# Attention and a routed expert layer on one core: experts in 7 single and 15 double blocks, the first layer turned in the double ones

### Which function is being tuned?

```python
B, S, H, F, E = (8, 128, 192, 768, 6); TOP_K = 2
xf = x.reshape(-1, h)
gate_scores = xf @ gate_w + gate_b
topk_scores, topk_idx = jax.lax.top_k(gate_scores, TOP_K)
topk_weights = jax.nn.softmax(topk_scores, axis=1)
hmid = jax.nn.gelu(jnp.einsum('nh,ehf->nef', xf, w1) + b1, approximate=False)
expert_out = jnp.einsum('nef,efh->neh', hmid, w2) + b2
sel = jnp.take_along_axis(expert_out, topk_idx[:, :, None], axis=1)
out = jnp.einsum('nk,nkh->nh', topk_weights, sel)
x = x + attention(layernorm_c(x)); t = tokens(x); t = t + ffn(layernorm_t(t))
```

### What does the change do?

The same 37 blocks are taken as 7 single blocks and 15 pairs of 256 rows with one expert each. Single blocks work as before, with the first layer in three pieces of 256 columns. For a pair, a DMA copies the expert's first-layer weights from their place in SBUF to the fixed tile `fix`, in three pieces; the matmuls then take weights from `fix` as the standing operand and the 256 rows as the moving one, so that the result has the hidden units on the partitions. In pairs the hidden layer is no longer transposed. Tiles of the attention part and of the expert stage share SBUF room.

```diff
-TABLE = 11
+TABLE = 18
+SING, PAIR = 7, 15
+PIECE = 3
+PW = F // PIECE
+WIDE = 2 * P
...
+            fix = late("fix", [P, PIECE, 4, PW], f32r)
+            xh, xl, xm, xe = (late(n, [P, WIDE], f32r) for n in ("xh", "xl", "xm", "xe"))
+            hTh, hTl = (late(n, [P, FT, WIDE], f32r) for n in ("hTh", "hTl"))
+            wide = late("wide", [P, FT, WIDE])
...
+            def load_weights(p):            # SyncE
+                e = sp.value_load(exp_i[0:1, bass.ds(p + SING, 1)], min_val=0, max_val=E - 1)
+                for q in range(PIECE):
+                    if not isinstance(p, int) or p >= 1:
+                        sp.wait_ge(p_wup, PIECE * p - (PIECE - 1 - q))
+                    sp.dma_start(fix[:, q, 0:3, :].rearrange("p s c -> p (s c)").bitcast(f32),
+                                 w1[:, bass.ds(e, 1), q, 0:3, :].rearrange("p a s c -> p (a s c)").bitcast(f32)).then_inc(s_fix[q], 16)
+                    sp.dma_start(fix[0:REST + 2, q, 3, :].bitcast(f32),
+                                 w1e[:, bass.ds(e, 1), q, :].rearrange("p a c -> p (a c)").bitcast(f32)).then_inc(s_fix[q], 16)
+            def load_pair(p):
+                sp.wait_ge(v_ring, SING + 2 * p)
+                at = sp.value_load(off_i[0:1, bass.ds(p + SING, 1)], min_val=0, max_val=PADROW)
+                for n in range(2):
+                    sp.dma_start(rowin[n][:, :], routed[bass.ds(at + n * P, P), :]).then_inc(s_rowin[n], 16)
...
+            with sp.Fori(2, PAIR - 1) as p:
+                load_weights(p)
+                load_pair(p + 1)
...
+            def wide_gelu(p, q):            # ScalarE
+                act.wait_ge(p_wup, PIECE * p + q + 1)
+                if not isinstance(p, int) or p >= 1:
+                    act.wait_ge(v_wlo, PIECE * p - (PIECE - 1 - q))
+                act.activation(wide[:, 2 * q:2 * q + 2, :], up_ps[:, q, :].rearrange("p (f t) -> p f t", f=2),
+                               ACT.Gelu).then_inc(a_wgelu, 1)
+            def wide_hi(p, q):
+                act.wait_ge(a_wgelu, PIECE * p + q + 1)
+                act.activation(hTh[:, 2 * q:2 * q + 2, :], wide[:, 2 * q:2 * q + 2, :], ACT.Copy).then_inc(a_whi, 1)
...
+            with act.Fori(1, PAIR) as p:
+                wide_low(p - 1)
+                for q in range(PIECE):
+                    wide_gelu(p, q)
+                    wide_hi(p, q)
+            wide_low(PAIR - 1)
...
+            def wide_high(p):               # VectorE
+                dve.wait_ge(p_bx, p + SING + 1)
...
+                first, rest = bank[0][:, 0:WIDE], bank[0][0:REST, WIDE:2 * WIDE]
+                dve.tensor_copy(xh[:, :], first)
                 dve.tensor_copy(xe[0:REST, :], rest)
                 dve.tensor_copy(xm[0:REST, :], rest).then_inc(v_bxh, 1)
+                for n in range(2):
+                    dve.tensor_copy(ring[:, bass.ds(2 * p + SING + n, 1)], rowin[n][:, C:C + 1].bitcast(i32)).then_inc(v_ring, 1)
+            def wide_rest(p):
...
+                dve.tensor_tensor(xl[:, :], first, xh[:, :].bitcast(f32), ALU.subtract)
                 dve.tensor_tensor(xm[REST:P, :], rest, xm[0:REST, :].bitcast(f32), ALU.subtract).then_inc(v_bx, 1)
+            def wide_lo(p, q):
+                dve.wait_ge(a_whi, PIECE * p + q + 1)
...
+                dve.tensor_tensor(hTl[:, 2 * q:2 * q + 2, :], wide[:, 2 * q:2 * q + 2, :],
+                                  hTh[:, 2 * q:2 * q + 2, :].bitcast(f32), ALU.subtract).then_inc(v_wlo, 1)
+            def wide_blk(p, more):
+                wide_out(p - 1)
+                for q in range(PIECE - 1):
+                    wide_lo(p, q)
+                if more:
+                    wide_high(p + 1)
+                wide_lo(p, PIECE - 1)
+                if more:
+                    wide_rest(p + 1)
...
+            def wide_up(p):                 # TensorE
+                pe.wait_ge(v_bx, p + SING + 1)
+                for q in range(PIECE):
+                    pe.wait_ge(s_fix[q], 32 * p + 32)
+                    if not isinstance(p, int) or p >= 1:
+                        pe.wait_ge(a_wgelu, PIECE * p - (PIECE - 1 - q))
...
+                    for f in range(2):
+                        for k, (part, of, rows) in enumerate(products):
+                            ins = mm(up_ps[:, q, f * WIDE:(f + 1) * WIDE], fix[0:rows, q, of, f * P:(f + 1) * P],
+                                     part[0:rows, :], start=k == 0, stop=k == len(products) - 1)
+                    ins.then_inc(p_wup, 1)
+            def wide_down(p):
...
+                pe.wait_ge(v_yrow, 2 * p + SING)
+                for f in range(FT):
+                    if f % 2 == 0:
+                        pe.wait_ge(v_wlo, PIECE * p + f // 2 + 1)
+                    at = e * (FT * 2 * C) + f * 2 * C
+                    for n in range(2):
+                        mm(bank_y(n)[:, 0:2 * C], hTh[:, f, n * P:(n + 1) * P], w2f[:, bass.ds(at, 2 * C)], start=f == 0,
+                           stop=False)
+                        ins = mm(bank_y(n)[:, 0:C], hTl[:, f, n * P:(n + 1) * P], w2f[:, bass.ds(at, C)], start=False,
+                                 stop=f == FT - 1)
...
+            with pe.Fori(0, PAIR - 2) as p:
+                wide_down(p)
+                wide_up(p + 1)
+                wide_rows(p + 2)
```

More of the change, by code:

```diff
@@ L97, in program @@
         places = sb("places", [P, 2 * NT + 1], i32)
[L98 to L101, removed]
         gb, lg = sb("gb", [P, EP]), sb("lg", [P, EP])
-        w1h, w1m, w1l = (sb(n, [P, E, F], f32r) for n in ("w1h", "w1m", "w1l"))
-        w1e = sb("w1e", [REST + 2, E, F], f32r)
+        w1 = sb("w1all", [P, E, PIECE, 4, PW], f32r)
+        w1h, w1l, w1m = (w1[:, :, :, n, :] for n in range(3))
@@ L106, in program @@
+        w1e = w1[0:REST + 2, :, :, 3, :]
         w2s = sb("w2s", [P, E * FT, 2 * C], f32r)
         b2all = sb("b2all", [P, E * C])
[L108 to L111, removed]
         ones = sb("ones", [P, P], bf16)
-        earlier = sb("earlier", [P, P], bf16)
         arena = sb("arena", [P, 4 * RC])
-        c_block = arena[0:1, 3 * RC:3 * RC + NBLK * E].rearrange("p (a b) -> p a b", a=NBLK)
@@ L128, in program @@
-        b1parts = [w1l[0:E, E - 1 - k, :] for k in range(2)]
-        xin = [sb("xin", [CH, 2, P]), arena[0:CH, RC:RC + 2 * P].rearrange("p (k n) -> p k n", k=2)]
-        xpad = sb("xpad", [P, ROW])
-        xn = xpad[:, 0:C]
[L133 to L137, removed]
+        c_block = arena[0:1, 3 * RC:3 * RC + NUNIT * E].rearrange("p (a b) -> p a b", a=NUNIT)
@@ new lines, in program, with early @@
+        c_upto = arena[0:1, 3 * RC + NUNIT * E:3 * RC + NUNIT * E + E * E].rearrange("p (a b) -> p a b", a=E)
+        c_row = arena[0:1, 3 * RC + (NUNIT + E) * E:3 * RC + (NUNIT + E) * E + NUNIT]
+        c_all = arena[0:1, 3 * RC:3 * RC + (NUNIT + E) * E + NUNIT]
+        ytok = sb("ytok", [P, NT, 2 * CG])
+        with ExitStack() as attention:
+            def early(name, shape, dt=f32):
+                return sb(name, shape, dt, attention)
+            wq, wk, wv = (early(n, [CH, 2, C]) for n in ("wq", "wk", "wv"))
+            wo = early("wo", [CH + 1, 2, 2 * CG])
+            gw = early("gw", [CH, 2, EP])
+            xg = early("xg", [CH, 2, CG])
+            raw1 = [early(f"raw1_{n}", [P, F]) for n in range(2)]
+            raw2 = [early(f"raw2_{n}", [P, FT // 2, C]) for n in range(2)]
+            bias = early("bias", [P, 2, NH, L], bf16)
+            eye = early("eye", [P, P], bf16)
+            earlier = early("earlier", [P, P], bf16)
+            xin0 = early("xin", [CH, 2, P])
+            xpad = early("xpad", [P, ROW])
+            xnT = early("xnT", [CH, 2, P])
+            qT = early("qT", [CH, 2, P])
+            kbd = early("kbd", [CH, 2, 2, 2, L])
+            vbd = [early(f"vbd{n}", [P, 2, NH // 2, 2, HD + 1]) for n in range(2)]
+            soft = early("soft", [P, 3 * NH * L])
+            oT = early("oT", [CH + 1, 2, P])
+            osb = early("osb", [P, C])
@@ new lines, in program, with late @@
+        with ExitStack() as experts_stage:
+            def late(name, shape, dt=f32):
+                return sb(name, shape, dt, experts_stage)
+            fix = late("fix", [P, PIECE, 4, PW], f32r)
+            xh, xl, xm, xe = (late(n, [P, WIDE], f32r) for n in ("xh", "xl", "xm", "xe"))
+            hTh, hTl = (late(n, [P, FT, WIDE], f32r) for n in ("hTh", "hTl"))
+            wide = late("wide", [P, FT, WIDE])
+            ylow = [late(f"ylow{n}", [P, C]) for n in range(2)]
+        with ExitStack() as end:
+            z = [sb(f"z{n}", [P, C], f32, end)[:, :] for n in range(4)]
+            apart = [sb(f"apart{n}", [P, C], f32, end)[:, :] for n in range(len(APART))]
+            oc_more = [sb(f"oc{n}", [CH, 2, 2 * P], f32, end) for n in range(4)]
@@ L138, in program @@
+        sb("stages", [P, STAGES])
+        hid = wide[:, 0:3, :].rearrange("p a b -> p (a b)")
+        b1raw = b2all[0:E, 0:F].rearrange("e (q c) -> e q c", q=PIECE)
```

(201 more changed lines are left out.)

115 lines of the change are left out of this document (67 added, 48 removed).

### What does the profiler show before the change?

One profiled execution on the slowest core, in us unless ns is written; L12 is line 12 of the kernel. 1 busy time (PEld: TensorE's weight loads), 2 busy tenths in 40 slices (PEclk: granted clock), 3 DMA queues, 4 the chain that ended last, 5 costly groups with the idle time before them and its releaser, 6 DMA issues.

```text
span 356.4 us, 10676 instructions
## 1 busy us (share of the span) xinstructions
PE 316.4 (89%) x3060; PEld 290.8 (82%) x3061; DVE 233.3 (65%) x864; ACT 172.9 (49%) x397; POOL 157.3 (44%) x203
## 2 busy tenths in 40 slices
PE   5999999999999999740799999999999999999525
PEld 4788888888888888520699999999999999999423
DVE  7864478888788877665456666666666666666245
ACT  1351666667676577411144444444444444444225
POOL 1773236776766767363023333333333333333400
PEclk9999999999999999755799999999999999999958
DMA  5865212222322212202101111111111111110178
GB/s 127 199 178 154 57 51 79 72 89 76 112 88 67 77 56 94 76 23 62 30 23 50 47 43 44 44 36 44 44 35 44 45 38 51 45 35 22 35 244 286
DMA packets 25614, 26.94 MB, mean 76 GB/s; under 512 B 4241, under 2 KB 22898, under 8 KB 25594
## 3 DMA queue, kind: packets, MB, share of 16 engines
q1 hardware_dynamic: 21850, 20.20, 19.8%
q0 software_dynamic: 3312, 6.33, 5.2%
q10 hardware_dynamic: 432, 0.15, 0.2%
HBM read 18.05 MB, written 9.08 MB: 76 GB/s over the span
## 4 chain that ended last, share of the span: by engine, by line
PE 82%; DVE 7%; DMA 3%; issue 3%; POOL 1%; ACT 1%; ACTq 0%; SPq 0%; DVEq 0%; POOLq 0%
PE bank L1080 38%; PE up_ps L1080 25%; PE up_ps L1335 7%; PE up_ps L1157 3%; PE up_ps L1149 2%; PE bank L1109 2%; DVE soft L1065 2%; PE bank L1314 1%; PE bank L1149 1%; PE bank L1117 1%; PE bank L1315 1%; PE bank L1203 1%; DMA w2s<-made 1%; DMA osb<-in_relT 1%; DMA routed<-row,slot 1%
## 5 line engine op out<-in xcount | busy, mean ns | idle before, releaser
L532 POOL DMA_INDIRECT made<-row,dest x37 | 36.8, 994 | 97.9 <-DVE row L1033 97.9
L1080 PE MATMUL bank<-w2s,split 128*128 x444 | 71.9, 311 | 1.4 <-DVE split L1024 1.4
L1080 PEld LDWEIGHTS bank<-w2s,split 128*128 128x128 f32 x444 | 64.2, 189 | 1.7 <-issue 1.6
L1024 DVE TENSOR_TENSOR split<-up_ps,split 128x384 fp32r<-128x384 f32 x74 | 37.8, 553 | 41.7 <-ACT split L679 41.7
L672 ACT ACTIVATE soft<-up_ps 128x768 f32<-128x768 f32 x37 | 30.0, 812 | 44.5 <-PE up_ps L1080 44.5
L1080 PE MATMUL up_ps<-w1h,split 128*128 x148 | 41.8, 364 | 1.7 <-DVE split L1019 1.5
L679 ACT ACTIVATE split<-up_ps 128x384 fp32r<-128x384 f32 x74 | 32.3, 489 | 11.3 <-PE up_ps L1335 11.3
L488 POOL DMA_INDIRECT routed<-row,slot x32 | 32.8, 1024 | 9.4 <-issue 9.4
L686 ACT ACTIVATE soft<-bank 128x192 f32<-128x192 f32 x37 | 12.3, 332 | 43.6 <-PE bank L1080 23.0
L1335 PE MATMUL up_ps<-cst,soft 128*128 128x128 f32 x222 | 30.3, 272 | 0.7 <-ACT soft L672 0.7
L527 POOL TENSOR_TENSOR soft<-soft,b2all 128x192 f32<-128x192 f32 x37 | 22.6, 611 | 17.3 <-ACT soft L686 16.5
(11 more groups left out here) (186 smaller groups left out, 726.8 us busy)
## 6 DMA issues: line engine op xcount, KB each, us to landing
row<-routed SPq DMA_DIRECT2D x37, 97.0 KB, 1.9
raw<-in_w SPq DMA_DIRECT2D x12, 288.0 KB, 3.2
w2s<-made SPq DMA_DIRECT2D x8, 384.0 KB, 5.5
raw<-in_w SPq DMA_DIRECT2D x12, 192.0 KB, 3.8
raw<-in_w SPq DMA_DIRECT2D x6, 384.0 KB
xin<-in_x SPq DMA_DIRECT2D x8, 96.0 KB, 2.0
arena<-in_x SPq DMA_DIRECT2D x8, 96.0 KB, 2.0
out<-arena SPq DMA_DIRECT2D x4, 192.0 KB, 3.5
```

The lines of the kernel that those rows point to most:

```text
L532: pool.indirect_dma_start(out=made[:, :], out_offset=bass.IndirectOffsetOnAxis(ap=dest[par][:, :], axis=0), in_=yrow[par][:, 0:C], in_offs ...
L1024: dve.tensor_tensor(hTl[:, 3 * n:3 * n + 3, :], up_ps[:, 2 + n, 0:3 * P].rearrange("p (a b) -> p a b", a=3), hTh[:, 3 * n:3 * n + 3, :].bi ...
L1080: return pe.matmul(o, a, b_, start=start, stop=stop)
```

### How fast was the old version?

| | before |
|---|---|
| time, median of 3 | 355.44 us |
| profiled execution | 358.21 us |
| its span | 356.4 us |
| PE busy | 316.4 us (89%) |
| DVE busy | 233.3 us (65%) |
| ACT busy | 172.9 us (49%) |
| POOL busy | 157.3 us (44%) |
| stretch 186 to 334 us: PE, DVE, ACT, POOL busy | 146.63, 92.42, 68.73, 55.78 us of 148.00 |
| the same stretch: granted TensorE clock, DMA share | 1.00, 0.14 |

### What was expected?

TensorE was taken to bound the expert stage; 1.0 us saved in each of 15 pairs and 4.5 us added once gave 355.4 - 15 + 4.5 = 344.9, predicted as 345 us, range 338 to 357.

### Faster or slower?

The kernel now needs 2.3% more time.

The changed kernel takes 363.03 us, the median of 5 runs, against 355.44 us for the kernel before. The ratio is 1.0229, with a 95% interval of 1.0173 to 1.0285: it is slower, and the interval leaves open whether by more than 2%. One of the five executions, in a slow state, took 1506.83 us; the ratio leaves it out. The profiled execution took 365.14 us, with a span of 363.3 us against 356.4 us before.

What follows compares the result with a forecast made beforehand.

Steps and rivals of the forecast that it cites:

- The step that failed: Expert-stage pairs: copies of about 1.38 MB per pair, some 185 GB/s, and row loads were expected to fit beside the matmuls.
- The slower side: Expert-stage pairs: copies queued with row loads, or VectorE's chain, hold a pair to about 9.2 us; 368 us; slower, chance 0.17.
- TensorE's own sum: Expert-stage pairs: removing transposes saves 1.30 us, first layer takes 3.6 instead of 3.5; net 1.2 us saved per pair.
- the weight loads hide: First layer of pairs: 0.12 us per matmul; if weight loads don't hide, 0.14 us each and a kernel near 352.
- The floor of a pair: Expert-stage pairs on TensorE: near 7.45 us, with second-layer columns kept; 0.2 us of stall was allowed beyond it.
- VectorE's chain: Between a pair's turned rows and next first layer: casts, copies, low part, subtractions, 2.9 to 3.3 us behind 3.4 us.
- The terms added once: Outside the steady pairs: table steps, draining at the end, single blocks and filling the first pair, in all 4.5 us.
- The step from the single blocks to the first pair: Start of the pairs: filling the first pair costs about 1 us, once.
- The seven single blocks: Single blocks ahead of the pairs: 15 shorter first-layer matmuls in each add 0.5 us in all.
- The table: Table ahead of the expert stage: seven more dependent steps add about 1.2 us, once.
- Draining two blocks: End of the kernel: two blocks instead of one drained, adding about 1.8 us, once.

### Why was the prediction wrong?

The forecast was 345 us: a pair was to take 7.65 us where two old blocks take 8.65, which saves 15 us in fifteen pairs, less 4.5 us added once. Measured were 363.03 us, slower by 2.3% (1.7 to 2.9).

**The main cause is SyncE's issue time.** Per pair SyncE issues six weight copies and two row loads and reads two table entries. That takes it 8.69 us in the trace, without a single wait, while TensorE's own work for a pair is 3.62 + 0.44 + 3.65 = 7.71 us. So a pair takes 8.61 us, as much as two old blocks (8.65), and the saving is nil. With only the row loads and the read of their address moved to ScalarE's queue, the pair took 7.75 us and the kernel 352.01 us, 0.9945 of the kernel before. With a third of the bytes in the large copies and as many copies, it stayed at 361.69 us. With no weight copies after the first pair it took 352.98 us. So the time for issuing counts, and not the traffic: in all these kernels the row loads landed 2.0 to 2.1 us after their issue (medians), at 47 to 226 GB/s.

**The step that failed** put the weight copies and row loads beside the matmuls at no cost: "each piece has most of a period to land, so I expect it to fit". It weighed the copies by bytes, 185 GB/s, and by bytes they fit: 226 GB/s ran beside a TensorE that was busy for 94.41 of 95.00 us. What it costs SyncE to issue a DMA was not in the sum. Medians after: 0.53 us for a copy of 128 rows, 0.80 for one of 66 rows, 0.34 for a row load, 0.78 for reading the row address. The page on DMA in the Trainium skill ("DMA: Bandwidth & Descriptors", section "Issuing engines are not separate DMA queues") says that starting DMAs from several engines saves only the sequencer's time for starting them, usually small beside the DMA. For one DMA the traces agree: a row load took 0.34 us to issue and landed 2.0 us after the issue began, and moving the row loads to another engine saved SyncE's time and left their landing at 2.1 us. But these times add up over a round: of its 8.7 us the eight DMA instructions took 4.7, two table reads 1.05, and small register instructions, the branch and gaps the other 3.

**The slower side was seen, with the cause half right.** As a way to end slower the prediction named "the copies, queued in one line with the row loads", at 9.2 us a pair and 368 us. The line was the place, but the queue that held the pair was of instructions on SyncE, not of bytes behind each other. It had a chance of 0.17.

**TensorE's own sum held.** 256 columns were put at 0.12 us a matmul; 3.62 / 30 = 0.121 was measured, so the weight loads hide. The floor of a pair was put at 7.45 us; it is 7.7, because the second layer takes 3.65 us where two old ones took 2 x 1.69 = 3.38. Why it does was not isolated.

**VectorE's chain did hide.** Between the turned rows and the next first layer it was feared to need 2.9 to 3.3 us behind 3.4 us of second layer. In the run with the row loads on ScalarE, at 7.75 us a pair, it ended 2.9 us behind the turned rows (245.86 to 248.80 us), the next first layer started at 249.39, and TensorE was busy for 94.41 of 95.00 us.

**The terms added once were mis-sized.** The step from the single blocks to the first pair was put at 1 us; 6.6 were measured, 4.4 of idle and 2.2 at the lower clock behind it. The new pairs write both output banks, so the first pair's second layer needs the rows of the last single block written out first, and VectorE, in its order, split the second pair's rows before that. With the last single block's second layer put ahead of the first pair's first layer, ScalarE's half of that block ahead of the first gelu, and the writes ahead of the split, the clock did not fall and the kernel took 359.39 us; the three were not tried one by one. The seven single blocks were put at 0.5 us and came out 2.3 longer; 1.35 of it lie up to the second turned hidden layer, where the clock stood at 0.5 until 177.3 us instead of 174.0, and no run isolates that. The table was put at 1.2 us and took 5.59 instead of 3.64 us from its first to its last step, so 1.95. Draining two blocks was put at 1.8: from the last second layer to the landing of the last rows 6.09 us pass instead of 4.48, so 1.6. Behind that another 2.3 us are lost up to the end, in reading the rows back and turning them. There SyncE took 5.76 instead of 3.97 us to issue the eight reads, and the clock stood at 0.5 until 358.2 us instead of 348.1; no run here isolates that, and it stays open.

**Both losses repaired at once** give 348.14 us, 0.9766 of the kernel before, against 356.04 us for the kernel before on that chip: 7.9 us saved where 10.5 were forecast. With the row loads moved a pair saves 0.9 us, where 1.0 was forecast. What was predicted was thus roughly the kernel whose SyncE keeps up.

How late rows make a pause of about 1 us is read from the traces; no run changes it alone. Ahead of a second layer TensorE's queue goes round its loop and reads the expert's number. In the change it does so behind the start of the rows' transposes (256.53 us, the read at 257.01), and the second layer starts at 258.03. With the row loads on ScalarE it reads the number at 251.82 us, 1.2 us ahead of the transposes (253.01), and the second layer starts at 253.36. So rows that come just in time put this work, otherwise done beside the matmuls, between the transposes and the second layer.

### What carries over to other kernels?

Cost a DMA twice: by its bytes, and by the time that the issuing engine needs for it, added up over one round of its loop with register reads. An issuing engine that shows no waits in a loop, and whose round is as long as the loop's period, may be the bottleneck, even if the page of the profile never lists it as busy and the chain of waits names someone else. Move some of its DMAs to an engine that waits, and see whether the period falls; joining them was not tried here. Where a loop of a new shape is joined to an old one, look at which buffers the two share: a one-time stall can cost a second time by the clock behind it.

### What did the runs show of the hardware?

- Issuing a copy within SBUF took 0.53 us for 128 rows, whether a row had 3 KB or 1 KB, and 0.80 us for 66 rows of 1 KB. The page "DMA: Bandwidth & Descriptors" of the Trainium skill, in the section "Why a DMA increments its semaphore by 16 and not by 1", says that a DMA runs on the largest number of engines up to 16 that divides its rows, and that the issuing sequencer writes what is missing from 16 in the semaphore itself. By that, 66 rows run on 11 engines. The trace fits it: the semaphores of the three weight pieces were raised 419, 420 and 420 times in 15 pairs, 28 times a pair, which is 16 for the 128-row copy, 11 for the other and one more, for the sequencer. That this makes the longer issue is not shown here.
- Reading one row address from the table took SyncE 0.78 us (median of 15) right behind the copies' issues, 0.73 with a third of the bytes in the large copies, and 0.28 with no copies in the loop. With the row loads on ScalarE it was SyncE's read of the expert's number that stood right behind the copies, and it took 0.80 us (median of 15) instead of 0.27. Why is not shown.
- ScalarE paid 0.35 us for each row load and 0.69 for reading the address, and the pair did not suffer by it: ScalarE still waited 3.1 us a pair for the second layer (40.3 us in 13 times).
- A row load of 97 KB landed 2.0 to 2.1 us after its issue (medians), whether 47, 113, 200 or 226 GB/s of DMA traffic ran beside it.
